# First scores in pieces: batch 0's chain split into smaller steps, with new orders on all engines

**Trace summary.** How to read it: one execution, slowest core, us unless ns; L and a number is a source line. 1 busy time by engine, 2 the same in 40 slices (tenths; PEclk the granted TensorE clock), 3 DMA queues, 4 the chain that set the end, 5 groups by cost and what they waited for, 6 DMA issues and landing times.

```text
span 399.2 us, 5736 instructions
## 1 busy us (share of the span) xinstructions
PE 387.6 (97%) x2062; PEld 201.6 (51%) x2062; DVE 296.1 (74%) x507; ACT 263.4 (66%) x397; POOL 47.4 (12%) x45
## 2 busy tenths in 40 slices
PE   7799999999999999999999999999999999999995
PEld 3545644446554544455466444454454554555444
DVE  4999997765797978568898858365779786979511
ACT  3526876786698765588696668538667689766600
POOL 1400122102000800010000210402000300000013
PEclk9999999999999999999999999999999999999999
DMA  7800447269026375651575426488344397365735
GB/s 244 314 4 0 107 106 158 54 141 177 0 54 158 72 160 109 136 106 38 123 159 115 97 53 151 106 166 137 77 103 112 99 213 158 81 132 129 158 108 186
DMA packets 154979, 47.89 MB, mean 120 GB/s; under 512 B 151716, under 2 KB 152680, under 8 KB 154952
## 3 DMA queue, kind: packets, MB, share of 16 engines
q1 hardware_dynamic: 153552, 43.47, 49.5%
q0 software_dynamic: 1248, 4.06, 2.9%
q10 hardware_dynamic: 152, 0.00, 0.0%
HBM read 5.58 MB, written 4.19 MB: 24 GB/s over the span
## 4 chain that ended last, share of the span: by engine, by line
PE 88%; DVE 6%; ACT 2%; issue 1%; POOL 1%; POOLq 0%; DVEq 0%; ACTq 0%
PE sum_ps L1032 14%; PE sum_ps L1033 14%; PE sum_ps L1034 14%; PE score_ps L1032 12%; PE score_ps L1034 12%; PE score_ps L1033 12%; PE score_ps L1164 3%; PE score_ps L1192 3%; PE score_ps L1278 2%; PE score_ps L1178 1%; DVE pieces L626 1%; DVE bn_raw L861 1%; POOL xn_l L404 1%; ACT exps L464 1%; DVE negmax L830 1%
## 5 line engine op out<-in xcount | busy, mean ns | idle before, releaser
L626 DVE SCALAR_TENSOR_TENSOR pieces<-exps,recip,pieces 128x1024 f16<-128x1024 f32 x64 | 89.3, 1405 | 6.2 <-ACT pieces L476 5.9
L830 DVE TENSOR_REDUCE negmax<-score_ps 128x1 f32<-128x1024 f32 x64 | 77.8, 1215 | 15.2 <-PE score_ps L1164 8.2
L476 ACT ACTIVATE pieces<-exps,recip 128x1024 f16<-128x1024 f32 x64 | 72.1, 1138 | 18.1 <-DVE recip L838 15.3
L464 ACT ACTIVATE exps<-score_ps,negmax_s,block 128x1024 f32<-128x1024 f32 x32 | 38.4, 1199 | 22.6 <-DVE negmax_s L831 21.2
L464 ACT ACTIVATE exps<-score_ps,negmax_s,scales 128x1024 f32<-128x1024 f32 x32 | 38.4, 1200 | 18.7 <-DVE negmax_s L831 12.5
L1032 PE MATMUL score_ps<-xn_h,g_h 128*128 128x512 f16 x128 | 48.5, 379 | 0.3 <-DVE g_l L623 0.3
L1032 PE MATMUL sum_ps<-land,v_h 128*128 128x512 f16 x128 | 48.5, 379 | 0.0
L1034 PE MATMUL score_ps<-xn_h,g_l 128*128 128x512 f16 x128 | 48.5, 379 | 0.0
L1033 PE MATMUL score_ps<-xn_l,g_h 128*128 128x512 f16 x128 | 48.5, 379 | 0.0
L1034 PE MATMUL sum_ps<-land,v_l 128*128 128x512 f16 x128 | 48.5, 379 | 0.0
L1033 PE MATMUL sum_ps<-land,v_h 128*128 128x512 f16 x128 | 48.5, 379 | 0.0
(11 more groups left out here) (242 smaller groups left out, 688.3 us busy)
## 6 DMA issues: line engine op xcount, KB each, us to landing
x<-in_x_dram SPq DMA_DIRECT2D x8, 512.0 KB, 4.4
out_dram<-x POOLq DMA_DIRECT2D x15, 256.0 KB, 3.2
land<-pieces SPq DMA_TRANSPOSE x64, 3.8
x<-in_L_conv_wk_dram SPq DMA_DIRECT2D x1, 256.0 KB, 5.6
x<-in_L_conv_wq_dram SPq DMA_DIRECT2D x1, 256.0 KB, 5.9
x<-in_L_conv_wo_dram SPq DMA_DIRECT2D x1, 256.0 KB, 6.1
x<-in_L_conv_wv_dram SPq DMA_DIRECT2D x1, 256.0 KB, 6.4
land<-in_L_conv_wd_dram SPq DMA_DIRECT2D x1, 256.0 KB, 6.0
```

What stands on the lines that cost most here:

```text
L464: act.activation(exps[:, n % DEPTH, :], score_ps[s][:, :], ACT.Exp, bias=negmax_s[:, at], scale=unit_of(use), accum_out=rowsum[:, at]).the ...
L476: act.activation(pieces[:, n % DEPTH, 0, :], exps[:, n % DEPTH, :], ACT.Copy, scale=recip[:, n % RING:n % RING + 1]).then_inc(high_piece, 1)
L626: return dve.scalar_tensor_tensor(dst, src, scale, high_part, ALU.mult, ALU.subtract)
L830: link(dve.tensor_reduce(negmax[:, at], ps[:, :], AX.X, ALU.max, negate=True))
```

**Old kernel.**

- time, median of 3: 400.05 us (399.82 to 401.85)
- profiled execution, its own time: 400.98 us
- its span: 399.2 us
- TensorE busy: 387.6 us (97%)
- VectorE busy: 296.1 us (74%)
- ScalarE busy: 263.4 us (66%)
- GpSimd busy: 47.4 us (12%)

**Reference program.**

```python
# block 0
h = group_norm(x, gn_w, gn_b)                     # 32 groups
q, k, v = conv1x1(h, wq, bq), conv1x1(h, wk, bk), conv1x1(h, wv, bv)
w = softmax(einsum('bcq,bck->bqk', q, k) / sqrt(C))
x1 = x + conv1x1(einsum('bqk,bck->bcq', w, v), wo, bo)
# block 1
att = einsum('bcn,bdn->bcd', x1, x1)              # over channels
feat_e = einsum('bcd,bdn->bcn', softmax(max(att) - att), x1)
fb, fc, fd = conv1x1(x1, wb, bb), conv1x1(x1, wc, bc), conv1x1(x1, wd, bd)
feat_p = einsum('bcm,bnm->bcn', fd, softmax(einsum('bkn,bkm->bnm', fb, fc)))
out = (beta * feat_e + x1) + (alpha * feat_p + x1)
```

**Change tried.** It brings the operations from the loads to the first score tile into another form and another order:

- x of batch 0 is loaded in four pieces instead of two; the bound of the norm (hb) is made on ScalarE, with a maximum over both halves instead of one
- A is written with its columns in halves, and its parts are made one half at a time
- the first 128 columns of G are a step of their own, GA; G.0.0 makes the other 384
- B goes to a PSUM tile of the sums, and no longer takes a turn of the three tiles
- the scales of V, D, B and of the sums are made in two steps, lS and lU; bounds and scales of the batches (bnd, sF, MX) are made for batch 0 and for batches 1 to 3 apart
- x0n, x0l change between VectorE and GpSimd; the statistics of batches 1 to 3 stand at other places
- 8 warm-up matmuls instead of 29; all five orders are new to their end

```diff
 PE_ORDER = """
-    WMx6 VT WMx6 MEAN.0 BG WMx2 VAR.0 WMx2 HX WO WMx2 AH TG A B WMx5 G.0.0 W WMx6 S0.0.0 S0.0.1 SV S0.0.2 S0.0.3 G.0.1 V.0.1 MEAN.1 V.0.0 VAR.1 S0.0.4
-    S0.0.5 S0.0.6 S0.0.7 O0.0.0x2 MX.0 O0.0.0x3 G.1.0 O0.0.0x3 S0.1.0 S0.1.1 S0.1.2 S0.1.3 O0.0.1x8 G.1.1 V.1.0
+    WMx3 VT WMx2 HX MEAN.0 WMx3 VAR.0 WO BG TG AH A B GA W G.0.0 SV S0.0.0 S0.0.1 S0.0.2 S0.0.3 G.0.1 V.0.0 V.0.1
+    MEAN.1 S0.0.4 VAR.1 S0.0.5 S0.0.6 S0.0.7 MX.0 O0.0.0x5 G.1.0 O0.0.0x3 S0.1.0 S0.1.1 S0.1.2 S0.1.3 O0.0.1x6 MX.1
...
-    S2.3.6 O2.2.1x2 FD.3.1 S2.3.7 O2.3.0x10 O2.3.1x1 TL O2.3.1x9
+    AT.3 O2.2.0x3 S2.3.3 O2.2.1x2 S2.3.4 S2.3.5 O2.2.1x3 S2.3.6 O2.2.1x3 ET.3 O2.2.1x2 S2.3.7 FD.3.1 O2.3.0x10 TL
+    O2.3.1x10
 ACT_ORDER = """
-    wqA bb wkA qb x0h.0.0 hWO x0h.0.1 x0h.1.0 hA x0h.1.1 cB hG.0.0 hW1 exp0.0.0 exp0.0.1 a0.0.0 hB exp0.0.2 hG.0.1
+    hb bb wkA wqA qb hWO x0h.0.0 x0h.0.1 x0h.1.0 hA x0h.1.1 cB hGA hW1 hG.0.0 exp0.0.0 a0.0.0 hB exp0.0.1 exp0.0.2
...
 DVE_ORDER = """
-    bn.0.0 bn.0.1 hb spread.0 gvar.0 hs st1.0 x0n.0.0 x0n.1.0 gs x0n.1.1 x0l.0.0 lA x0l.0.1 bn.1 gb bn.2 lG.0.0 aB
-    bn.3 max0.0.0 hw cb max0.0.1 r0.0.0 lS max0.0.2 lB max0.0.3 b0.0.0 r0.0.1 lG.0.1 r0.0.2 spread.1 lV.0.1 b0.0.1
-    gvar.1 lV.0.0 b0.0.2 r0.0.3 max0.0.4 b0.0.3 st1.1 max0.0.5 r0.0.4 lW xn.1.0 r0.0.5 bnd.0 xn.1.1 max0.0.6 b0.0.4
+    warm ones bn.0.0 bn.0.1 hs spread.0 off.0 gvar.0 st1.0 x0n.0.0 kb x0n.1.1 gs x0n.0.1 hw lA gb x0l.1.1 aB lGA
+    x0n.1.0 bn.1 bn.2 lG.0.0 max0.0.0 lS r0.0.0 max0.0.1 cb lU max0.0.2 lB r0.0.1 max0.0.3 b0.0.0 bn.3 lG.0.1
+    r0.0.2 lV.0.0 spread.1 r0.0.3 b0.0.1 lV.0.1 max0.0.4 b0.0.2 b0.0.3 off.1 lW gvar.1 max0.0.5 bnd.0 st1.1 xn.1.0
...
 POOL_ORDER = """
-    rstd.0 x0n.0.1 x0l.1.1 x0l.1.0 rstd.1 xnl.1.0 xnl.1.1 x1l.0.0 x1l.0.1 xnl.2.0 xnl.2.1 x1l.1.0 x1l.1.1 xnl.3.0
+    rstd.0 x0l.0.0 x0l.0.1 x0l.1.0 rstd.1 xnl.1.0 xnl.1.1 x1l.0.0 x1l.0.1 xnl.2.0 xnl.2.1 x1l.1.0 x1l.1.1 xnl.3.0
...
 SP_ORDER = """
-    Tx11 XD.0.0 Tx1 XD.0.1 Tx8 XD.1.0 Tx5 XD.1.1 Tx14 XD.2.0 Tx2 XD.2.1 Tx9 XD.3.0 Tx2 XD.3.1 Tx12
+    Tx10 XD.0.0 XD.0.1 Tx17 XD.1.0 XD.1.1 Tx14 XD.2.1 Tx1 XD.2.0 Tx10 XD.3.0 XD.3.1 Tx12
...
             for m in range(CH):
-                sp.dma_start(xs[0][:, m, :], x_dram[0, :, m, :]).then_inc(x0_loaded[m], 16)
+                for h in range(CHUNKS):
+                    half = cols(h, QC)
+                    sp.dma_start(xs[0][:, m, half], x_dram[0, :, m, half]).then_inc(x0_loaded[m][h], 16)
...
+                if name == "hb":
+
+                    s, ps = full("VT")
+                    rows = ps[:, 0:2 * CH].rearrange("p (v m) -> p v m", m=CH)
+                    act.activation(x_bound[:, 0:2, 0, :], rows, ACT.Abs).then_inc(gn_abs, 1)
+                    act.activation(vecs[:, GN_W:GN_W + 2, :], rows, ACT.Copy).then_inc(score_done[s], 1)
+                    act.wait_ge(gn_abs, 1)
+                    for m in range(CH):
+                        last = act.activation(vecs[:, H_BOUND, m:m + 1], x_bound[:, 0, 0, m:m + 1], ACT.Identity,
+                                              scale=DEVIATION, bias=x_bound[:, 1, 0, m:m + 1])
+                    last.then_inc(gn_bound, 1)
+                    act.wait_ge(gn_bound, 1)
+                    act.wait_ge(consts_made, 7)
+                    for m in range(CH):
+                        last = act.activation(x_diag[:, m, :], ident[:, :], ACT.Copy, scale=vecs[:, H_BOUND, m:m + 1])
+                    last.then_inc(h_diag_made, 1)
...
+                elif name == "hGA":
+
+                    act.wait_ge(g_bias_made, 1)
+                    act.wait_ge(first_g_full, 1)
+                    s, used, _ = SCORE["GA"]
+                    ps = score_ps[s]
+                    high(g_h[:, 0, 0:P], ps[:, 0:P], vecs[:, G_BIAS, 0:1]).then_inc(first_g_high, 1)
+                    full("GA")
+                    high(g_h[:, 1, 0:P], ps[:, QC:QC + P], vecs[:, G_BIAS, 1:2]).then_inc(score_staged[s], 1)
...
-            def spread(ps, g):
+            def spread(g):
...
+                within = spread_sb[:, 0:count * RUNS]
+                dve.wait_ge(bn_made, GROUPED[g].stop)
+                dve.tensor_scalar(within, bn_parts[g][:, :, 2], RUNS / N, EPS, ALU.mult, ALU.add)
+                s, ps = wait_full(f"MEAN.{g}")
...
-            def x_bounds():
+            def x_bounds(g):
...
-            def x_scales():
+            def x_scales(g):
...
+            def first_g(use):
+
+                pe.wait_ge(xn0_split[0], CH)
+                s, ps = enter(use)
+                for m in range(CH):
+                    if m:
+                        done("AH")
+                    else:
+                        pe.wait_ge(a_made, 1)
+                    for k in range(CH):
+                        last = product(ps[:, m * QC:m * QC + P], both(a_w, every, k, cols(m)), both(xn_p, every, k, slice(0, P)),
+                                       k == 0, k == CH - 1)
+                    last.then_inc(score_full[s] if m else first_g_full, 1)
...
             def scores0(use, b, j):
-                done(f"G.{b}.{j // QT}")
-                xn_ready(b)
+                first = (b, j) == (0, 0)
+                if first:
+                    pe.wait_ge(first_g_made, 1)
+                    pe.wait_ge(xn0_split[0], CH)
+                else:
+                    done(f"G.{b}.{j // QT}")
+                    xn_ready(b)
                 s, ps = enter(use)
                 for n in range(2):
+                    if first and n:
+                        pe.wait_ge(xn0_split[n], CH)
                     for k in range(CH):
+                        if first and k and n == 0:
+                            done("GA")
...
```

More of the change, by code:

```diff
@@ L36 @@
[L36 to L40, removed]
@@ L47 @@
[L47 to L51, removed]
@@ L210, in dual_attention_kernel @@
         spread_sb = sb("spread_sb", [P, (BATCH - 1) * CH * RUNS])
-        GMEAN, VARIANCE, GVAR, RSTD, GAIN, SHIFT, OFFSET = range(7)
-        stat = sb("stat", [P, 7, BATCH, CH])
+        GMEAN, GVAR, RSTD, GAIN, SHIFT, OFFSET = range(6)
+        stat = sb("stat", [P, 6, BATCH, CH])
+        RING = 8
         power = sb("power", [P, BATCH - 1, CH])
-        RING = 8
         negmax, negmax_s, rowsum, scaled, recip = (
@@ L242, in dual_attention_kernel @@
         turned = several("turned", CHUNKS)
-        x0_loaded = several("x0_loaded", CH)
+        x0_loaded = [several(f"x0_loaded_{m}", CHUNKS) for m in range(CH)]
         x_loaded = several("x_loaded", BATCH)
@@ L335, in _ @@
             load_x(2)
-            for use in ("AH", "B"):
-                s, used, _ = SCORE[use]
-                sp.wait_ge(score_full[s], used + 1)
+            s, used, _ = SCORE["AH"]
+            sp.wait_ge(score_full[s], used + 1)
+            sp.wait_ge(b_full, 1)
             sp.wait_ge(wot_turned, 1)
@@ L645, in spread @@
                 link(dve.tensor_tensor(square[:, 0:count, :], diff[:, 0:count, :], diff[:, 0:count, :], ALU.mult))
-                return dve.scalar_tensor_tensor(spread_sb[:, 0:count * RUNS], bn_parts[g][:, :, 2], RUNS / N,
-                                                square[:, 0:count, :].rearrange("p k r -> p (k r)"), ALU.mult, ALU.add)
-            def group_var(ps, g):
+                dve.tensor_tensor(within, within, square[:, 0:count, :].rearrange("p k r -> p (k r)"), ALU.add)\
+                    .then_inc(score_done[s], 1)
@@ L655, in affine, with for_all, offset @@
+            def for_all(g, n):
+                b = GROUPED[g]
+                return vecs[:, n, :].unsqueeze(1).broadcast_to([P, b.stop - b.start, CH])
+            def offset(g):
+                b = GROUPED[g]
+                link(dve.scalar_tensor_tensor(stat[:, OFFSET, b, :], stat[:, GMEAN, b, :], -1.0, for_all(g, U_W),
+                                              ALU.mult, ALU.mult))
             def affine(g):
                 b = GROUPED[g]
-                def for_all(n):
-                    return vecs[:, n, :].unsqueeze(1).broadcast_to([P, b.stop - b.start, CH])
@@ new lines, in affine @@
+                if g == 0:
+                    for m in range(CH):
+                        last = dve.tensor_scalar(stat[:, SHIFT, 0, m:m + 1], stat[:, OFFSET, 0, m:m + 1],
+                                                 stat[:, RSTD, 0, m:m + 1], vecs[:, U_B, m:m + 1], ALU.mult, ALU.add)
+                else:
+                    link(dve.tensor_tensor(stat[:, OFFSET, b, :], stat[:, RSTD, b, :], stat[:, OFFSET, b, :], ALU.mult))
+                    last = dve.tensor_tensor(stat[:, SHIFT, b, :], for_all(g, U_B), stat[:, OFFSET, b, :], ALU.add)
@@ L779, in x_bounds @@
+            def x_bounds(g):
+                b = GROUPED[g]
+                count = b.stop - b.start
+                dve.wait_ge(rstd_made, g + 1)
+                dve.tensor_tensor(x_bound[:, 0, b, :], stat[:, GVAR, b, :], stat[:, RSTD, b, :], ALU.mult)
+                link(magnitude(x_bound[:, 1, b, :], stat[:, GMEAN, b, :]))
```

(87 more changed lines are left out.)

240 lines of the change are left out of this document (127 added, 113 removed).

**After the run.** Slower: a run takes 0.73% more time than it did.

| | before | changed |
|---|---|---|
| time, median | 400.06 us (399.82 to 401.85) | 403.73 us (402.66 to 404.47) |
| ratio, 95% interval | | 1.0073 (1.0051 to 1.0096) |
| profiled execution, its own time | 400.98 us | 402.66 us |
| its span | 399.2 us | 400.8 us |
| TensorE busy | 387.6 us | 387.4 us |

What follows compares the result with a forecast made beforehand. It took TensorE as the bound, with 387.6 us asked in a span of 399.2. 4 us of its work brought forward less 1 us given back made net 3 us, from 400.05 to 397.0 us, range 395.0 to 399.4.

Steps and rivals of the forecast that it cites:

- the gain at the start: Loads to first scores: TensorE's dense stretch starts earlier, with 4 us of its work brought forward.
- the price behind it: Behind the new start: 1 us taken off the gain, for VectorE's small operations and steps standing behind its statistics.
- The shift 1.3 us sooner: Start, batch 0: bound of the norm off VectorE and mean ahead of idle matmuls bring the shift 1.3 us forward.
- First G at 17 us instead of 19: Start: splitting A and making only 128 columns of G start first G near 17 us, not 19.04; about 2 us.
- its way to the other side: First G: 8 warm-up matmuls leave TensorE slow, about 6 us of work doubles, added waits; 402.5 us; slower by over 0.5%: 0.06.
- Four us brought forward: Up to the scores: about 2 us by first G, another 2 from weight matmuls and bounds ahead and short first G.
- One us given back: VectorE, busy 9.64 of 10 us at 50 to 60, has more small operations; 1 us off the gain.
- can hardly add to a busy engine: Behind the dense stretch's start: the new orders hardly change the time, as TensorE has almost no idle time there.

**Why the prediction was wrong.**

The prediction was 397.0 us (395.0 to 399.4), 3 us faster; measured was 403.73 us, 3.7 slower. Two terms of it were wrong, the gain at the start and the price behind it.

**The shift 1.3 us sooner.** It was to come from taking the bound off VectorE and the idle matmuls from ahead of the mean. The shift was ready at 12.33 us instead of 12.57: 0.24 us. The bound did leave VectorE, but the scale of xn (hs) took its place ahead of the statistics' second half, and the last of four pieces of x was there only at 7.20 us, after both halves had been there by 5.48 us. With x in two loads the statistics ended at 6.77 us instead of 7.89 and the first scores came 0.64 us sooner.

**First G at 17 us instead of 19.** It came at 18.93 us in one execution and at 19.65 in another. One reason is TensorE's rate: A took 3.04 to 3.62 us where before its two halves took 1.03 us each, so A's high part began only at 17.07 us (17.63 in the second execution), when TensorE had made A, though its scale was ready at 16.48. But a full rate would have brought this forward by only about these 0.6 to 1.2 us, by estimate, for the scale itself was 0.8 us later than before (15.65), though the shift was earlier. Ahead of it VectorE took 1.52 us for an operation on xn that took 0.55 us at 12.37 us; it ran from 13.25 us on beside one of GpSimd (13.33 to 14.49 us). Last, B stood between A and first G (1.89 and 2.42 us); in the second execution first G started right behind it. Filling one gap with four more warm-up matmuls did not help: A took 3.62 us.

The prediction had the slow rate as its way to the other side, with 402.5 us, and gave it too little chance. It was right that 8 warm-up matmuls in place of 29 leave the engine slow, and that a wait or two would come. But it placed the slow rate at first G, for 6 us of dense work, and there the rate was full: first G's 128x128 matmuls start 0.05 to 0.06 us apart in both executions. That 402.5 lies near the measured time is luck.

**Four us brought forward.** The first scores came at 24.29 us in one execution (402.66 us) and at 25.31 in another (403.76 us, near the median), against 25.24; the second half of G (G.0.1), the next common step, 1.16 and 0.21 us sooner. So of the 4 us about 1 came in the first and next to nothing in the second. The short first G and the weights ahead of the scores hardly paid, because first G was not earlier.

**One us given back, because VectorE is full.** 1.9 us were given back between 36 and 71 us, from G.0.1 to the first scores of batch 1, and another 1.1 behind. This was the step that failed most plainly: the sentence that the new orders behind "can hardly add to a busy engine". They took from it. Before, TensorE had one wait in that stretch, 0.37 us; after, five with 2.28 us in all. With the statistics of batch 3 left out, 2.2 us of VectorE's work in the middle of that stretch, the kernel took 403.57 us, as much as the changed one (403.56), and TensorE's stretch was 34.47 us instead of 34.63. So this work of VectorE does not set it.

**What does.** The main cause of the slower kernel is that the new orders behind the first scores make TensorE wait, mostly for score tiles: 1.9 us of the 2.7 by which the span of an execution near the median is longer, 1.6 of them for score tiles and 0.3 for transposed pieces. That it is the orders and not the new start shows where the old orders stood behind the new start: from G.0.1 to the end of batch 0's last score tile TensorE took 19.01 us, as before (19.01), against 20.13 and 20.11 us in the changed kernel. This is from one execution. That kernel as a whole took 411.26 us, for it lost 8.7 us in waits where the orders were joined and 3.8 us at half rate behind them.

Three PSUM tiles go round among all steps, so each step waits until the third step ahead of it has been read. Before, the order was V.0.1 MEAN.1 V.0.0 VAR.1 S0.0.4, where V is a product with B and MEAN and VAR are the group means for batches 1 to 3: these two, read in a few tenths, stood between the V steps and the scores, and S0.0.4 took the tile of a mean. After, it is V.0.0 V.0.1 MEAN.1 S0.0.4 VAR.1: V.0.1 takes the tile of S0.0.3, where it took that of S0.0.2, and waits for its exponential (0.30 us); S0.0.4 takes that of V.0.0 and waits for its low part (0.38); VAR.1 takes that of V.0.1 (0.53), as it did before, but V.0.1 is now the second of the V steps and its low part starts at 46.22 us instead of 43.16. The fourth wait, 0.29 us for transposed pieces, is at the first sum. The fifth, 0.78 us where there were 0.37, is for the exponential of S0.0.6, which ScalarE had put behind two additions that waited for scales; and of these scales VectorE took 0.98 us for one operation of 5 columns, to the end of one of GpSimd, where the next took 0.15.

Swapping this exponential ahead of the additions and a low part of V ahead of other pieces gave 402.75 us beside 403.56 (the intervals overlap) and 0.4 us of the stretch. It took away the waits of 0.53 and 0.78 us and brought a new one of 0.81 us for an exponential, at S0.0.6, which takes the tile of S0.0.4 where it took that of VAR.1 before. That the waits are there, that the orders bring them and that the statistics of batch 3 are not behind them is shown; that the places of the two means cause the first three is read from the order and was not tried by itself.

**What stays open.** 1.1 us between 71 and 370 us. TensorE's idle time there is as before (0.8 us); 0.4 us of the rest is the second MX matmul, which spreads the bounds of batches 1 to 3, and 0.4 us the four products of channels, 12.5 us instead of 12.1. With the old orders from the first scores on this stretch took 298.36 us, as before (298.61) and less than the changed kernel's 299.52 and 299.73, with the second MX ahead of it. With the old orders from batch 1 on the kernel took 403.29 us and the stretch 299.77, with 0.86 us lost at the seam and the second MX inside. So the later orders too seem to cost some tenths, and which of their steps do isn't known. The remaining 1 us of the 3.7 is the difference between executions: the one profiled before took 400.98 us where 400.06 is the median. Joining new and old orders at 90 us took 410.37 us and says nothing on the cause.

**What to carry to other kernels.**

A busy engine can lose by a new order: where a few buffers go round in fixed turns, write down beside every step which step's buffer it takes and when that one is read, before any order is changed. A gain at the start is worth only what the ordinary execution keeps of it: look at the start in more than one trace, and see whether TensorE's first real matmuls already run at their full rate. When two orders are joined to bisect a change, the seam makes waits of its own, and slow matmuls behind them, that can be larger than what is looked for. Then compare stretches that lie clear of the seam between steps that all the kernels have, take work away in place, as with the statistics of batch 3, or swap single neighbours.

**What the runs showed of the hardware.**

The granted clock stands at 1.00 (the level of 2.4 GHz) in every stretch of the changed kernel's start, but its first three warm-up matmuls took 1.46 us, as long as six did at 23.47 us before the change, and A took 3.04 to 3.62 us for what took 2.06 before. The durations, not that column, show that the engine was at half rate until it was in A in one execution (B, right behind it, took 1.89 us as before the change, 1.97) and until it was in B in the other (2.42 us). Before the change the rate had risen by 9.5 us, where two warm-up matmuls took 0.59 us (1.03 at half rate), behind 12 of them with only a transpose between. The Trainium skill, "TensorE: Matmul & The Clock Gate", section "What's actually happening", says that the number of slow matmuls at a start differs from run to run of one kernel. The two traces of the changed kernel agree: B took 1.89 us in one and 2.42 in the other.

Later in a kernel the column does show it. With old orders joined on behind the first scores TensorE idled for 4.82 us, to 67.8 us; from 67.7 to 72.4 us the granted clock was 0.50 (the level of 1.2 GHz), and ten 128x512 matmuls started 0.43 us apart instead of 0.22, which cost 2.1 us. Behind a wait of 3.84 us in the same kernel it was 0.52 from 35.0 to 38.5 us, and behind one of 2.57 us in the kernel joined at 90 us 0.50 from 101.7 to 104.9 us.

Two small operations of VectorE that make the wide bound took 1.40 us at 16.99 us, against 0.47 before (at 29.45 us). They ended when GpSimd's subtraction had (17.15 and 1.15 us long). GpSimd's timeline after:

```profile
17.15 1.15 POOL L424 TENSOR_TENSOR xn_l<-xn,xn_h 128x512 f16<-128x512 f32 x1 [2.67 <-DVE xn L722]
```

The Trainium skill, "SBUF — State Buffer", section "Who interferes with whom", says that VectorE in a mode that uses both of its ports and GpSimd shut each other out for a whole instruction. The trace agrees. In that execution this held up A's low part by up to 0.8 us: its first high part was made at about 17.5 us. The operation on xn that took 1.52 us instead of 0.55, at 13.25 us, ran beside GpSimd in the same way.

x of batch 0 in four loads of 256 KB reached VectorE at 3.5, 4.4, 5.6 and 7.2 us, and its last piece at 6.6 to 7.5 us in all eight traces with four loads. In two loads of 512 KB all of it was there by about 5.5 us in one execution (and in the one before the change), but the last piece only at 8.60 us in another.
